# Two-layer graph kernel: the fourth attention product goes ahead of T, four x products ahead of the first, and the first v product ahead of the third addition

## What was changed

On TensorE, in a step: x products 0 to 3 come ahead of attention product 0, and x products 4 to 7 behind it; attention product 3 comes behind attention product 2, ahead of T, where it stood behind the spread norms; v product 0 takes its place there, ahead of the third and fourth addition. In step 0, T products 0 and 1 come ahead of the x products, where they stood between the attention products. On ScalarE, relu tiles 0 and 1 each go ahead of the half of the output norm that they followed, relu tile 3 goes ahead of the copies of T, and the first v tile is taken out ahead of the exponentials. VectorE, GpSimd and SyncE keep their programs.

```diff
--- before.py
+++ after.py
@@ -479,9 +479,6 @@
                             k_rows(r)
                         if k == 1:
                             turn_q()
-                        if k == 3:
-                            t_product(0)
-                            t_product(1)
 
                 def turn_q():
 
@@ -606,10 +603,16 @@
                     pe.transpose(bank[7][0:4 * NC, 0:P], ab_cols[:].rearrange("p t k -> p (t k)"), ident[:])\
                       .then_inc(s["ab_out_mm"], 1)
 
+                if at(p, 0):
+                    t_product(0)
+                    t_product(1)
+                if new:
+                    for k in range(4):
+                        wx_product(k)
                 if l0 and p > 0:
                     agg_product(0)
                 if new:
-                    for k in range(8):
+                    for k in range(4, 8):
                         wx_product(k)
                 if at(p, 0):
                     attention()
@@ -624,18 +627,17 @@
                         agg_product(2)
                         if new:
                             turn_q()
+                        agg_product(3)
                     for k in range(4):
                         t_product(k)
                 add_transposed(0)
                 add_transposed(1)
                 norm_rows()
-                if l0 and p > 0:
-                    agg_product(3)
-                if not l0:
+                if p > 0:
                     v_product(0)
                 add_transposed(2)
                 add_transposed(3)
-                if l0:
+                if at(p, 0):
                     v_product(0)
                 v_product(1)
                 v_product(2)
@@ -947,16 +949,17 @@
                     z_hi_tile(7)
                     vb_tile(q, 6)
                     xw_and_att_hi()
+                    relu_tile(q, 0)
                     o_norm(0)
-                    relu_tile(q, 0)
+                    relu_tile(q, 1)
                     if new:
                         q_out_rows()
                     o_norm(1)
-                    relu_tile(q, 1)
                     if new:
                         uv_columns(r)
                         cut_columns()
                     relu_tile(q, 2)
+                    relu_tile(q, 3)
                     t_copy(0)
                     if new:
                         uv_rows(0)
@@ -967,7 +970,7 @@
                         h_hi_tile(k)
                     t_shifted(0)
                     t_shifted(1)
-                    relu_tile(q, 3)
+                    v_hi_tile(0)
                 else:
                     for g in range(8):
                         z_hi_tile(g)
```

## The computation

```python
# layer 0, on x (B, C=256, N=512)
q = einsum('c,bcn->bn', wq, x); k = einsum('c,bcn->bn', wk, x)
s = q[:, None, :] + k[:, :, None]
att = softmax(where(s > 0, s, 0.01 * s), -1)
agg = einsum('bcn,bmn->bcm', x, att)
x = layernorm(x + relu(einsum('oc,bcm->bom', adj, agg) + bm[None, :, None]))

# layer 1, on h = x (B, 256, D=512)
z_l = h @ W_lang.T; z_g = h @ W_grav.T; v = h @ W_V.T
zn = z_l / max(norm(z_l), 1e-8)
A_l = max(zn @ zn.T, 0) * not_eye
d2 = max(sq + sq.T - 2 * z_g @ z_g.T, 0);  A_g = exp(-d2 / (2 sigma^2)) * not_eye
K = w_l * row_norm(A_l * adj) + (1 - w_l) * row_norm(A_g * adj)
out = layernorm(h + (K @ v) @ W_O.T)
```

## Baseline

| | |
|---|---|
| median of 3 runs | 1025.31 us (1024.17 to 1027.19) |
| the profiled execution: its own time | 1025.82 us |
| span of the profiled execution | 1023.7 us |
| TensorE (PE) busy | 982.8 us, 96% of the span |
| VectorE (DVE) busy | 773.3 us, 76% |
| ScalarE (ACT) busy | 631.8 us, 62% |
| GpSimd (POOL) busy | 396.8 us, 39% |
| granted TensorE clock | 0.997 of full speed |

### Profiler output for the unedited kernel

One profiled execution on the slowest core, in us unless ns is written; L12 is line 12 of the kernel. 1 busy time (PEld: TensorE's weight loads), 2 busy tenths in 40 slices (PEclk: granted clock), 3 DMA queues, 4 the chain that ended last, 5 costly groups with the idle time before them and its releaser, 6 DMA issues.

```text
span 1023.7 us, 17374 instructions
## 1 busy us (share of the span) xinstructions
PE 982.8 (96%) x5953; PEld 593.1 (58%) x5953; DVE 773.3 (76%) x2370; ACT 631.8 (62%) x1228; POOL 396.8 (39%) x373
## 2 busy tenths in 40 slices
PE   8998999999999999999999999999999999999997
PEld 5655647456564745656475564746556474655663
DVE  5886795959778596877859687695977869597657
ACT  2766666575766657676665766656576665757423
POOL 0524443343534334353433444344253534435201
PEclk9999999999999999999999999999999999999999
DMA  7010221404133140412315041141313314132211
GB/s 267 1 42 22 66 60 63 124 20 126 43 104 83 64 124 8 123 57 84 103 63 124 1 129 58 64 124 61 85 42 105 83 63 124 55 51 83 42 42 41
DMA packets 87655, 77.31 MB, mean 76 GB/s; under 512 B 64704, under 2 KB 65552, under 8 KB 85776
## 3 DMA queue, kind: packets, MB, share of 16 engines
q1 hardware_dynamic: 86896, 76.04, 26.0%
q10 hardware_dynamic: 672, 0.17, 0.1%
HBM read 43.52 MB, written 16.95 MB: 59 GB/s over the span
## 4 chain that ended last, share of the span: by engine, by line
PE 64%; ACT 10%; DVE 8%; issue 4%; DMA 3%; POOL 2%; ACTq 0%; DVEq 0%; POOLq 0%
PE bank L306 20%; PE bank L308 20%; PE bank L307 19%; ACT z_hi L788 3%; ACT att_hi L707 3%; PE bank L538 3%; DMA ab_row<-ab_line 2%; DVE o_stat L1124 2%; POOL att_lo L1677 2%; DVE z_lo L1369 2%; ACT bank L696 1%; DVE att L1253 1%; PE bank L573 1%; ACT o L857 1%; PE bank L313 1%
## 5 line engine op out<-in xcount | busy, mean ns | idle before, releaser
L1677 POOL TENSOR_TENSOR att_lo<-att,att_hi 128x512 f16<-128x512 f32 x128 | 149.4, 1170 | 81.2 <-ACT att_hi L707 80.6
L306 PE MATMUL bank<-ht_hi,z_hi 128*128 128x256 f16 x512 | 139.5, 272 | 5.1 <-ACT y L736 5.1
L308 PE MATMUL bank<-ht_hi,z_lo 128*128 128x256 f16 x512 | 139.5, 273 | 0.0
L307 PE MATMUL bank<-ht_lo,z_hi 128*128 128x256 f16 x512 | 139.5, 273 | 0.0
L1647 POOL TENSOR_TENSOR att_lo<-h,att_hi 128x512 f16<-128x512 f32 x60 | 74.1, 1257 | 115.9 <-ACT att_hi L834 70.8
L1663 POOL TENSOR_TENSOR x_lo<-x_in,x_hi 128x1024 f16<-128x1024 f32 x28 | 59.2, 2132 | 144.7 <-ACT x_hi L830 144.7
L1369 DVE TENSOR_TENSOR z_lo<-bank,z_hi 128x512 f16<-128x512 f32 x128 | 87.5, 684 | 27.3 <-ACT z_hi L788 26.8
L788 ACT ACTIVATE z_hi<-bank 128x512 f16<-128x512 f32 x128 | 75.9, 593 | 44.3 <-PE bank L308 44.0
L306 PE MATMUL bank<-att_hi,xw_hi 128*128 128x512 f16 x224 | 85.4, 381 | 15.0 <-POOL att_lo L1677 15.0
L1253 DVE SCALAR_TENSOR_TENSOR att<-ab_row,u_col,bank 128x512 f32<-128x512 f32 x120 | 87.8, 742 | 14.4 <-ACT bank L696 11.4
L306 PE MATMUL bank<-wvo_hi,ht_hi 128*128 128x512 f16 x256 | 97.0, 379 | 0.0
(11 more groups left out here) (216 smaller groups left out, 2453.7 us busy)
## 6 DMA issues: line engine op xcount, KB each, us to landing
x_in<-in_x SPq DMA_DIRECT2D x16, 1024.0 KB, 5.2
out_y<-o SPq DMA_DIRECT2D x30, 512.0 KB, 5.4
ab_row<-ab_line SPq DMA_DIRECT2D x14, 1024.0 KB, 4.8
uv_row<-q_line SPq DMA_DIRECT2D x14, 512.0 KB, 4.4
agg_t<-in_wl SPq DMA_DIRECT2D x4, 256.0 KB, 3.7
y<-in_wg SPq DMA_DIRECT2D x1, 1024.0 KB, 9.4
o<-in_wv SPq DMA_DIRECT2D x1, 1024.0 KB, 11.6
h<-in_woT SPq DMA_DIRECT2D x1, 1024.0 KB, 13.8
```

The source lines that it names most:

```text
L306: pe.matmul(dst, ah, bh, start=(i == 0 and first), stop=False, skip_group_check=skip)
L307: pe.matmul(dst, ah, bl, start=False, stop=False, skip_group_check=skip)
L308: last = pe.matmul(dst, al, bh, start=False, stop=(i == n - 1), skip_group_check=skip)
L1677: pool.tensor_tensor(att_lo[:, n[0], n[1], :], att[:, g % 3, :], att_hi[:, n[0], n[1], :], ALU.subtract).then_inc(s["att_lo_done"], 1)
```

## On the chip

The edit saved 1.1% of the run time.

The changed kernel takes 1015.04 us, the median of four runs (1013.26 to 1017.05), beside 1026.25 us before in the same comparison (1024.17 to 1027.5). The ratio is 0.9893, 95% interval 0.9866 to 0.9921: about 11 us faster. Forecast were 1021 us between 1014.5 and 1026.5, so the time lies in the range, near its fast end, and the gain is two and a half times the one forecast.

A forecast was written before the change was run, and what follows sets the result against it. TensorE, busy 96% of the span, was taken to bound the kernel. Some 1.4 us freed per step against about 1.1 us of new waits nets 4 to 5 us over 13 steps: 1021 us, between 1014.5 and 1026.5.

The forecast's parts named there:

- The attention wait is covered by the x products: Before the first attention product: four x products, 2.7 us, move ahead and cover its low-tile wait, leaving an estimated 0.45 us.
- The last attention product covers the wait for the relu tile: Ahead of T: the last attention product, 2.6 us, moves there and covers the relu wait, 5.1 us over 13 times.
- That product is missed behind the norms, where VectorE then is the bound: Behind the spread norms: TensorE needs 16.0 us, VectorE's chain stays 16.9 us; TensorE waits about 1.1 us per step.
- The net of a steady step, 0.3 to 0.4 us: Per steady step: some 1.4 us freed, about 1.1 us waited; net 0.3 to 0.4 us, 4 to 5 us over 13 steps.
- The other side: VectorE's chain grows half a microsecond from the early v eviction on ScalarE; each step loses 0.3 us, 1029 us; slower 0.16.

## Review

### Why the direction was right, the steady step in part by luck, and the size too small

The main cause of the 11 us is that four x products moved ahead of the attention product that TensorE waited for. With those products put back and all else as changed, the kernel took 1030.41 us against 1015.04 us, and the wait for the attention low tiles was back, 15.7 us in all. A second cause is step 0: with its two T products put back alone it took 1020.88 us. The third part of the change, the last attention product ahead of T, worked against the other two: with it put back, along with v product 0 and ScalarE's order, the kernel took 1006.23 us; these three were not measured one by one. By the ratios to the kernel before, the two helpful parts alone give 2.1%, and the third takes 1.0% back, which leaves the 1.1% measured.

Point by point:

- *The attention wait is covered by the x products.* Right. The wait of 15.0 us in 14 steps shrank to one of 0.9 us, in the step that has no x products. The 0.45 us that the fourth x product was forecast to wait in each step for a low half of z was too much: all such waits in the changed kernel come to 1.2 us in two places.
- *The last attention product covers the wait for the relu tile.* Right: 5.1 us in 13 steps became none.
- *That product is missed behind the norms, where VectorE then is the bound.* Right that VectorE then sets the step. This is shown by a kernel that only moved two of VectorE's operations on one tile, an addition and its statistics, from that stretch into idle time: 1007.03 us. The size was close in part by luck. Forecast were 1.1 us a step, from a VectorE chain that keeps its 16.9 us; one ordinary step lost 0.54 and 0.41 us at the turn of K and 0.36 us at the turn of the attention columns, 1.3 us. But that chain had changed inside. The addition of y tile 3 took 1.45 us in ten of the 13 steady steps, where it had taken 0.96 us in an ordinary step before. In these ten steps, and in none of the other three, the trace lists a wait of TensorE at the turn of K. In the other three the addition took 0.69, 0.96 and 0.72 us, and TensorE lost 0.56, 0.87 and 0.59 us at the two turns. The chain was 17.05 us long in the ordinary step, 16.55 us where the addition took its old 0.96 us, and 16.31 us where it took 0.69. So the 16.9 us of the forecast were somewhat too long without the longer addition and too short with it.
- *The net of a steady step, 0.3 to 0.4 us.* Met by the ordinary step, with the luck just told: the median distance between two turns of the columns went from 59.90 to 59.56 us, while the three steps without the longer addition took 58.80, 59.11 and 58.83 us, 0.8 to 1.1 us less than before. Two of them are about as short as the median step of 58.77 us in the kernel with the last attention product, v product 0 and ScalarE's order put back, so most of what this third part cost a step comes with the longer addition. The mean went from 60.23 to 59.62 us, so over 13 steps 8.05 us came from what was sized at 4 to 5 us. Of the 3.6 us by which this exceeds 13 times the change of the median, 1.9 us lie in those three short steps and 1.7 us in steps that are longer than the ordinary one: these exceeded it by 4.35 us in all before and by 2.7 us after. In the kernel before one of them took 62.89 us: TensorE waited 2.21 us for the attention low tiles there, and soon behind that wait, from 635.05 to 637.61 us, products of 512 columns start 0.43 us apart instead of 0.22, the lower of the clock's two levels (1.2 GHz of 2.4); the mean granted clock of the 10 us around it was 0.83. The changed kernel has long steps too, of up to 60.60 us. How many long steps an execution has was not tested.
- *The step that failed: the sum has no term for step 0.* The prediction tells of the steady step only, though the change to TensorE's order in step 0 was in the diff. There TensorE waited 4.3 us in all between its x products for low tiles of VectorE, and two T products that were ready to run stood behind them. Put ahead, they fill that time; the first turn of the columns came at 132.02 instead of 136.47 us. Put back alone, they cost 4.5 to 5.8 us. That is about as much as the whole gain of 4 to 5 us that was forecast for the 13 steady steps.
- *What the end of the pipeline did.* Also not in the sum: from the last turn of the columns to the end, the span grew from 104.18 to 105.18 us. In the step without x products the attention wait stays, and the wait at the turn of K comes on top.
- *The other side.* The forecast named a VectorE chain that grows by half a microsecond, as the first v tile is taken out ahead of the exponentials on ScalarE, and a kernel that gets slower by it. Up to the tiles of K the chain did grow by half a microsecond, from 7.55 to 8.04 us, but by the addition of y tile 3, and in the steady step read here VectorE does not wait for the exponentials. From the start of the masked norms to the attention columns it grew only from 16.9 to 17.05 us, in part because a wait of 0.24 us for ScalarE's half of z went away there.

The term for step 0 could have been read from the trace of before: the six waits of step 0 were in the timeline, and the diff moved two products of 2.6 us each right ahead of them.

### What to carry to other kernels

A product that is moved to cover a wait is missing where it stood: compare, for the stretch that it leaves, TensorE's time without it with the time of the chain that runs beside it on the other engine. Judge the parts of a change one by one, since here two parts alone gave 2.1% and the whole 1.1%. And read the first and the last step of a pipeline as closely as the steady one: a branch that runs once in sixteen steps was worth about as much as the forecast for thirteen. A moved product also shifts when other engines run beside each other, so an instruction that the change does not touch, here one addition on VectorE, can take longer.

### What the runs showed of the hardware

The addition of y tile 3 on VectorE, which reads two tiles from SBUF, takes 0.69 us, 0.96 us or 1.45 us in the changed kernel, by what GpSimd does at the time. In a steady step of that kernel it starts at 534.57, while GpSimd is in three subtractions that run from 532.07 to 535.46, and takes 1.45 us:

```profile
532.07 3.39 POOL L1650 TENSOR_TENSOR att_lo<-h,att_hi 128x512 f16<-128x512 f32 x3 [3.57 <-ACT a_g L805]
```

Where it took 0.69 and 0.96 us the GpSimd group was the longer one, 3.92 and 3.84 us:

```profile
414.44 3.92 POOL L1650 TENSOR_TENSOR att_lo<-h,att_hi 128x512 f16<-128x512 f32 x3 [3.91 <-ACT a_g L805]
...
473.64 3.84 POOL L1650 TENSOR_TENSOR att_lo<-h,att_hi 128x512 f16<-128x512 f32 x3 [3.16 <-ACT a_g L805]
```

The additions beside these two groups:

```profile
416.65 0.69 DVE L1264 TENSOR_TENSOR y<-y,x_in 128x512 f32<-128x512 f32 x1
...
475.50 0.96 DVE L1264 TENSOR_TENSOR y<-y,x_in 128x512 f32<-128x512 f32 x1
```

The three shortest steps of the changed kernel (58.80, 59.11 and 58.83 us) are the ones in which it took 0.69, 0.96 and 0.72 us; in the ordinary step of 59.56 us it took 1.45 us. The 0.76 us between 0.69 and 1.45 lie on VectorE's chain and come out again in the step. In the kernel before the ordinary step had 0.96 us, and GpSimd's group of 3.85 us started 0.83 us behind the masked norms, at 540.40; in the changed kernel's step it starts 0.21 us behind them, as VectorE now waits 0.53 us for the spread norms ahead of them, and GpSimd, which is released by ScalarE, does not. Its group before the change:

```profile
540.40 3.85 POOL L1647 TENSOR_TENSOR att_lo<-h,att_hi 128x512 f16<-128x512 f32 x3 [3.16 <-ACT a_g L803]
```

The Trainium skill, "SBUF — State Buffer", section "Who interferes with whom", says that a VectorE instruction with two SBUF inputs contends with a GpSimd instruction that reads SBUF, and that the order of issue decides which of the two is held up. By that rule the addition is held for what is left of the subtraction that is running when it starts, and the next subtraction waits for the addition. The trace agrees in both directions. With a third of 3.39 us, 1.13 us, as an estimate for one subtraction, 0.89 us of the third were left where the addition took 1.45 us, 0.40 us of the second where it took 0.96 us, and 0.05 us of the second where it took 0.69 us; the addition was longer than 0.69 us by 0.76, 0.27 and 0 us. In the last two cases the GpSimd group is the longer one, as its third subtraction waits.
